# x loaded into the accumulator, the bias as the first table's initial content, and the bounds of the parts spread by TensorE

## The diff under test

x is loaded straight into `xb_sb`, the accumulator, which VectorE and ScalarE now read too; POOL's four additions of the bias are gone, and POOL instead copies the bias seven times into `b_rows`, with which the first table is filled in place of zeros. The bounds no longer go to DRAM and back: VectorE multiplies them into six diagonal matrices, and TensorE multiplies a matrix of ones with these, so that every partition has all bounds in PSUM. Their reductions move from the first to the second part. The negated means and the addition of epsilon move from VectorE to ScalarE, whose roots come ahead of h. SyncE's issues are put in another order, one group's edges are loaded later, ScalarE fills the second table two quads earlier, and VectorE scales the first quad of the last part before the places of the first turn.

```diff
@@ -110,11 +109,13 @@
         area_x = sb("area_x", [P, NT * F], F32)
         area_h = sb("area_h", [P, NT * F], F32)
         area_g = sb("area_g", [P, NT * F], F32)
-        x_sb = area_x[:].rearrange("p (t f) -> p t f", f=F)
         h_sb = area_h[:].rearrange("p (t f) -> p t f", f=F)
         g_sb = area_g[:].rearrange("p (t f) -> p t f", f=F)
         xb_sb = sb("xb_sb", [P, NT, F], F32)
+        x_sb = xb_sb
         b_sb = sb("b_sb", [P, F], F32)
+        b_rows = sb("b_rows", [P, 7, F], F32)
+        eps = sb("eps", [P, 1], F32)
         wx_sb = sb("wx_sb", [F, F], F32)
         we_sb = sb("we_sb", [P, F], F32)
         stats = sb("stats", [P, NT, 6], F32)
...
@@ -194,6 +195,9 @@
         Ms_ps = bank("Ms_ps")
         Ys_ps = bank("Ys_ps")
         rank_ps = R_ps[0:1, 3 * 512 - P:3 * 512]
+        ends_ps = [TC_ps[:, 0:3 * P], R_ps[:, 2 * 512:2 * 512 + 3 * P]]
+        diag = area_x[:, 0:6 * P].rearrange("p (a c) -> p a c", c=P)
+        ones_f = area_x[:, 6 * P:7 * P]
         hT_ps = [R_ps[:, 0:512], R_ps[:, 512:1024]]
         g_ps = [Mr_ps, Or_ps, Ms_ps, Ys_ps]
         G_BANKS = len(g_ps)
...
@@ -404,23 +408,16 @@
 
             load_redges(0, 0)
             load_edges(0, 0)
+            sp.wait_ge(zeros_set, 1)
+            sp.dma_start(g_dram[NP:NP + P, :], zeros[:, 0:F]).then_inc(g_out, 16)
+            load_edge_weights()
+            load_edges(1, 1)
+            load_redges(1, 1)
             sp.wait_ge(by_chunk_set, 1)
             sp.dma_start(src_dram.rearrange("(g c) -> g c", c=2 * GROUP), src_by_chunk.rearrange("g r c -> g (r c)")).then_inc(by_chunk_out, 16)
-            sp.wait_ge(ends_set, 2)
-            for a in range(2):
-                sp.dma_start(ends_dram[a, 0:P].unsqueeze(1), ends[:, a, 0:1]).then_inc(ends_out, 16)
-                sp.dma_start(ends_dram[a, P:P + NG].rearrange("(p r) -> p r", r=2), ends[0:HALF_NG, a, 1:3]).then_inc(ends_out, 16)
-            sp.wait_ge(zeros_set, 1)
-            sp.dma_start(g_dram[NP:NP + P, :], zeros[:, 0:F]).then_inc(g_out, 16)
-            sp.wait_ge(ends_out, 64)
-            sp.dma_start(ends_bc[:].rearrange("p a g -> p (a g)"), ends_dram.rearrange("a g -> (a g)").partition_broadcast(P)).then_inc(ends_in, 16)
-            load_edge_weights()
-            load_edges(1, 1)
             sp.wait_ge(by_chunk_out, 16)
             load_sources(0, 0)
             load_sources(1, 1)
-            load_redges(1, 1)
-            load_edges(2, 2)
             for i in range(4):
                 sp.wait_ge(g_set, min(-(-cuts[i + 1] // QUAD), QUADS))
                 sp.dma_start(all_at(g_dram, cuts[i], cuts[i + 1]), g_sb[:, cuts[i]:cuts[i + 1], :]).then_inc(g_early_out if i < 2 else g_out, 16)
...
@@ -491,13 +488,26 @@
             act.wait_ge(zeros_set, 1)
             act.dma_start(w_last[None, 0:PAD], zeros[0:1, 0:PAD]).then_inc(w_out, 16)
 
-            def clear_table(r):
+            def start_table(r):
+
+                if r == 0:
+                    act.wait_ge(b_rows_set, 1)
+                    flat = tables[r].rearrange("n f -> (n f)").rearrange("(p h c) -> p h c", p=P, h=NT // 7)
+                    act.dma_start(flat, b_rows[:].rearrange("p t f -> p (t f)").unsqueeze(1).to_broadcast([P, NT // 7, 7 * F])).then_inc(table_set[r], 16)
+                    return
                 flat = tables[r].rearrange("n f -> (n f)").rearrange("(p h c) -> p h c", p=P, h=8)
                 act.dma_start(flat, zeros[:].unsqueeze(1).to_broadcast([P, 8, ZCOL])).then_inc(table_set[r], 16)
 
+            def roots(i):
+
+                t0, t1 = cuts[i], cuts[i + 1]
+                act.wait_ge(mean_set, i + 1)
+                act.activation(minus_mean[:, t0:t1], mv[:, t0:t1, 0], ACT.Copy, scale=-1.0).then_inc(minus_set, 1)
+                act.activation(sigma[:, t0:t1], mv[:, t0:t1, 1], ACT.Sqrt, bias=eps[:, 0:1]).then_inc(sigma_set, 1)
+
             def make_h(q):
                 t0, t1 = q * QUAD, min(q * QUAD + QUAD, NT)
-                act.wait_ge(mean_set, part_of(q) + 1)
+                act.wait_ge(minus_set, part_of(q) + 1)
                 for t in range(t0, t1):
                     last = act.activation(h_sb[:, t, :], x_sb[:, t, :], ACT.Relu, bias=minus_mean[:, t:t + 1])
                 last.then_inc(h_set, 1)
...
@@ -509,25 +519,21 @@
                     act.wait_ge(g_ready, q - 1)
                 act.copy(hT_sb[:, q % 2, 0:n, :], hT_ps[q % 2][:, 0:n * P].rearrange("p (t c) -> p t c", c=P)).then_inc(hT_set, 1)
 
-            def roots(i):
-                act.wait_ge(var_set, i + 1)
-                act.sqrt(sigma[:, cuts[i]:cuts[i + 1]], var_eps[:, cuts[i]:cuts[i + 1]]).then_inc(sigma_set, 1)
-
             for q in range(QUADS):
                 first, last = starts_part(q), q == QUADS - 1 or starts_part(q + 1)
-                make_h(q)
                 if first:
                     roots(part_of(q))
-                else:
+                make_h(q)
+                if not first:
                     copy_hT(q - 1)
                 if last:
                     copy_hT(q)
                 if q == 1:
-                    clear_table(0)
-                if q == 4:
-                    clear_table(1)
+                    start_table(0)
+                if q == 2:
+                    start_table(1)
                 if q == 9:
-                    clear_table(2)
+                    start_table(2)
 
             def scale(g, es, xs):
                 act.wait_ge(X_set, g + 1)
...
@@ -657,16 +664,11 @@
                 last.then_inc(consts_made if i < 2 else const_set, 1)
 
             pool.wait_ge(b_in, 16)
-            for i in range(4):
-                if i == 1:
-                    pool.wait_ge(src_in, 48)
-                    for r in range(2):
-                        last = pool.tensor_copy(src_by_chunk[:, r, :].rearrange("g (k j) -> g k j", k=CH), src_g[:, r, :].rearrange("g (j k) -> g k j", k=CH))
-                    last.then_inc(by_chunk_set, 1)
-                pool.wait_ge(x_in[i], loads_x(i))
-                t0, t1 = cuts[i], cuts[i + 1]
-                last = pool.tensor_tensor(xb_sb[:, t0:t1, :], x_sb[:, t0:t1, :], b_sb[:].unsqueeze(1).to_broadcast([P, t1 - t0, F]), ALU.add)
-            last.then_inc(x_bias_set, 1)
+            pool.tensor_copy(b_rows[:], b_sb[:].unsqueeze(1).to_broadcast([P, 7, F])).then_inc(b_rows_set, 1)
+            pool.wait_ge(src_in, 48)
+            for r in range(2):
+                last = pool.tensor_copy(src_by_chunk[:, r, :].rearrange("g (k j) -> g k j", k=CH), src_g[:, r, :].rearrange("g (j k) -> g k j", k=CH))
+            last.then_inc(by_chunk_set, 1)
 
             bound = pool.alloc_register("last_row")
             in_main = [True]
...
@@ -747,17 +751,31 @@
                 dve.tensor_scalar(turns_n[:], wider_n[:, 0:1], 1.0, None, ALU.add)
                 small(dve.tensor_scalar(passes_s[:], wider_n[:, 1:2], 1.0, None, ALU.add))
 
-            def normalize(i):
+            def spread_ends():
+
+                dve.wait_ge(dst_in, 64)
+                for a, op in enumerate((ALU.min, ALU.max)):
+                    dve.tensor_reduce(ends[:, a, 0:1], dst_r[:], AX.X, op)
+                    last = dve.tensor_reduce(ends[0:HALF_NG, a, 1:3], dst_s[:], AX.X, op)
+                small(last)
+                dve.tensor_copy(ends_f[:, :, 0:1], ends[:, :, 0:1])
+                small(dve.tensor_copy(ends_f[0:HALF_NG, :, 1:3], ends[0:HALF_NG, :, 1:3]))
+                dve.tensor_tensor(diag[:], ident[:].unsqueeze(1).to_broadcast([P, 6, P]),
+                                  ends_f[:].rearrange("p a c -> p (a c)").unsqueeze(2).to_broadcast([P, 6, P]), ALU.mult).then_inc(diag_set, 1)
+
+            def reciprocals(i):
                 dve.wait_ge(sigma_set, i + 1)
                 small(dve.reciprocal(rstd[:, cuts[i]:cuts[i + 1]], sigma[:, cuts[i]:cuts[i + 1]]))
-                for q in range(QUADS):
-                    if part_of(q) != i:
-                        continue
-                    n = min(QUAD, NT - q * QUAD)
-                    t0 = q * QUAD
-                    dve.wait_ge(g_ready, q + 1)
-                    dve.tensor_tensor(g_sb[:, t0:t0 + n, :], g_ps[q % G_BANKS][:, 0:n * P].rearrange("p (t c) -> p t c", c=P),
-                                      rstd[:, t0:t0 + n].unsqueeze(2).to_broadcast([P, n, F]), ALU.mult).then_inc(g_set, 1)
+
+            def normalize(q):
+                n = min(QUAD, NT - q * QUAD)
+                t0 = q * QUAD
+                dve.wait_ge(g_ready, q + 1)
+                dve.tensor_tensor(g_sb[:, t0:t0 + n, :], g_ps[q % G_BANKS][:, 0:n * P].rearrange("p (t c) -> p t c", c=P),
+                                  rstd[:, t0:t0 + n].unsqueeze(2).to_broadcast([P, n, F]), ALU.mult).then_inc(g_set, 1)
+
+            def quads_of(i):
+                return [q for q in range(QUADS) if part_of(q) == i]
 
             for i in range(4):
                 dve.wait_ge(x_in[i], loads_x(i))
...
@@ -767,17 +785,13 @@
                 small(last)
```

(50 more changed lines are left out.)

## The program it belongs to

```python
h = jnp.maximum(_layernorm(x, axis=-1), 0.0)
# _L0_gnn_ref(h, row=src, col=dst, norm=edge_weight, edge_attr, W, b):
msg_x = norm[:, None] * h[col]
agg = jax.ops.segment_sum(msg_x, row, num_segments=N_NODES)
msg_e = norm[:, None] * edge_attr
agg_e = jax.ops.segment_sum(msg_e, row, num_segments=N_NODES)
out = jnp.concatenate([agg, agg_e], axis=1) @ W + b
x = x + out
```

## Baseline

| | us |
|---|---|
| time, median of 3 runs (lowest to highest) | 2072.11 (2068.8 to 2074.93) |
| the profiled execution's own time | 2078.99 |
| its span in the profile | 2077.1 |
| busy: PE / DVE / ACT / POOL | 1737.6 / 1775.3 / 1085.2 / 1660.6 |
| mean share of DMA engines busy, 0 to 20, 20 to 40, 40 to 60, 60 to 80 us | 0.90, 0.57, 1.04, 0.76 |
| first indirect DMA of POOL (line 691) starts | 88.19 |

### One profiled run, no edit

How to read it: one execution, slowest core, us unless ns; L and a number is a source line. 1 busy time by engine, 2 the same in 40 slices (tenths; PEclk the granted TensorE clock), 3 DMA queues, 4 the chain that set the end, 5 groups by cost and what they waited for, 6 DMA issues and landing times.

```text
span 2077.1 us, 44348 instructions
## 1 busy us (share of the span) xinstructions
PE 1737.6 (84%) x14437; PEld 1541.0 (74%) x14437; DVE 1775.3 (85%) x4543; ACT 1085.2 (52%) x2584; POOL 1660.6 (80%) x999
## 2 busy tenths in 40 slices
PE   3588888888888898888888888888898888889871
PEld 2477777877777787777777877777787777778761
DVE  7689888888888898888888888888888888888754
ACT  3455555555555555555555555555555555555520
POOL 4288888888888888888888888888888888888881
PEclk9799999999999999999999999999999999999975
DMA  8755555555555555555555555555555555555437
GB/s 224 237 93 93 83 85 90 76 90 86 82 84 92 82 85 85 84 92 83 83 85 90 76 93 85 83 91 83 82 77 93 83 83 94 82 75 86 56 35 255
DMA packets 302226, 196.94 MB, mean 95 GB/s; under 512 B 111012, under 2 KB 268981, under 8 KB 301480
## 3 DMA queue, kind: packets, MB, share of 16 engines
q0 software_dynamic: 139968, 63.11, 32.7%
q1 hardware_dynamic: 157132, 116.60, 21.1%
q10 hardware_dynamic: 4890, 14.29, 1.9%
HBM read 114.20 MB, written 80.31 MB: 94 GB/s over the span
## 4 chain that ended last, share of the span: by engine, by line
PE 49%; DVE 20%; DMA 11%; issue 10%; POOL 7%; ACT 1%; SPq 1%; ACTq 0%; POOLq 0%; DVEq 0%
PE Mr_ps L1101 14%; PE Or_ps L1111 12%; DMA table<-area_g,index 9%; DVE area_x L865 8%; PE R_ps L1078 7%; POOL table L691 7%; PE Ys_ps L1053 6%; PE Ms_ps L1043 6%; DVE OH L851 2%; PE TC_ps L1092 2%; DVE xb_sb L873 2%; DVE area_x L856 2%; DVE rank L837 1%; DVE area_g L793 1%; DMA area_g<-table 1%
## 5 line engine op out<-in xcount | busy, mean ns | idle before, releaser
L691 POOL DMA_INDIRECT table<-area_g,index x972 | 1636.8, 1684 | 359.6 <-issue 222.2
L1101 PE MATMUL Mr_ps<-area_x 125*128 125x128 f32 x3136 | 471.9, 289 | 207.4 <-DVE area_x L865 204.2
L1101 PEld LDWEIGHTS Mr_ps<-area_x 125*128 125x128 f32 x3136 | 391.9, 193 | 304.4 <-DVE area_x L865 291.1
L873 DVE TENSOR_TENSOR xb_sb<-xb_sb,Or_ps 128x384 f32<-128x384 f32 (+1 forms) x480 | 281.8, 587 | 233.3 <-PE Or_ps L1111 229.6
L1111 PE MATMUL Or_ps<-G_r,area_x 128*128 128x128 f32 x3136 | 446.4, 281 | 16.1 <-DVE xb_sb L873 16.1
L865 DVE SCALAR_TENSOR_TENSOR area_x<-ramp,area_x 125x128 f32<-125x128 f32 x1568 | 451.7, 346 | 0.0
L1078 PE MATMUL R_ps<-OH,pay 128*101 128x512 bf16 (+1 forms) x1920 | 439.4, 337 | 3.2 <-DVE OH L851 2.4
L578 ACT COPY area_x<-Mr_ps 128x384 f32<-128x384 f32 (+1 forms) x480 | 244.1, 508 | 337.1 <-PE Mr_ps L1101 330.8
L1111 PEld LDWEIGHTS Or_ps<-G_r,area_x 128*128 128x128 f32 x3136 | 393.5, 194 | 18.6 <-issue 18.6
L851 DVE TENSOR_SCALAR OH<-wide,pos,valid 128x1226 bf16<-128x1226 f16 x640 | 391.3, 612 | 0.1
L549 ACT COPY area_g<-Ys_ps 128x387 f32<-128x387 f32 x324 | 156.3, 482 | 400.4 <-DMA table<-area_g,index 318.8
(11 more groups left out here) (114 smaller groups left out, 1017.6 us busy)
## 6 DMA issues: line engine op xcount, KB each, us to landing
src_bc<-src_by_chunk_rows SPq DMA_DIRECT2D x162, 384.0 KB
ea_s<-in_edge_attr_dram SPq DMA_DIRECT2D x162, 96.0 KB
table<-area_g,index POOLq DMA_INDIRECT x972
ea_r<-in_edge_attr_dram SPq DMA_DIRECT2D x32, 320.0 KB
table<-zeros ACTq DMA_DIRECT2D x3, 3136.0 KB, 15.5
G_s<-g_rows SPq DMA_DIRECT2D x162, 32.0 KB, 3.6
area_h<-table SPq DMA_DIRECT2D x7, 448.0 KB, 8.2
area_x<-table SPq DMA_DIRECT2D x7, 448.0 KB, 9.3
```

The costliest lines, as they stand in the source:

```text
L691: pool.indirect_dma_start(tables[r], bass.IndirectOffsetOnAxis(index[:, s, k:k + 1], 0), rows[:, s, k, 0:F], None, bounds_check=bound, oob ...
L873: dve.tensor_tensor(xb_sb[:, h0:h0 + k, :], xb_sb[:, h0:h0 + k, :], Or_ps[:, 0:k * P].rearrange("p (k c) -> p k c", c=P), ALU.add).then_in ...
L1101: last = pe.matmul(Mr_ps[:, i * P:(i + 1) * P], XT[0:SLOTS, (par + s) % 2, h0 + i - HIS[s], 0:P], LW[0:SLOTS, (par + 1 + j) % 2, i, :], st ...
```

## Measured

Run time went down by 0.67%.

The changed kernel took 2058.05 us (median of 8 runs, 2051.1 to 2065.49) against 2073.47 us before (median of 8, 2068.52 to 2076.06): ratio 0.9933, 95% interval 0.9914 to 0.9951; 15.4 us by the medians, some 14 us by the ratio. The span of the profiled execution is 2057.7 us instead of 2077.1.

The account below looks back on a forecast made before the run. DMA traffic ahead of the loop was taken as the limit: 47 us of work from 20 us, ending near 67, some eight deferrable. First windows near 65, 13 us earlier: 2072.1 - 13 = 2059 us, range 2051 to 2067.

Parts of the forecast that it names:

- the loop and the final sum would keep their length: Main loop and final sum: length unchanged, so the gain is what the loop's start moves, 13 us.
- Two waits hold the start: Ahead of the loop: VectorE's 12.34 us negation beside POOL's additions, and SyncE's bounds broadcast only at 35.46; the change removes both.
- Blocked, not busy: VectorE's 12-column negation of the means, 12.34 us beside POOL's additions: taken for blocked without them.
- VectorE ready near 51 us instead of 60.97: VectorE's preparation before the loop: about 10 us earlier, near 51 instead of 60.97.
- The new bounds code: New bounds code and its product on VectorE: some 2 us more than the old reductions.
- SyncE free near 37 us: SyncE's queue before the loop: free near 37, stores of g following the products, the last issued near 50, not about 62.
- What limits it is traffic: DMA engines, 20 to 80 us: 47 us of work, packed ending near 67; some eight need not precede the windows' loads.
- strongest way to the other side: Earlier table fills crowd loads and stores of g; last store lands as late, time stays 2070 us; same 0.12.

## Afterwards

### Why the prediction was right, and which of its steps were not

The main cause of the measured gain is that the bounds no longer go through DRAM. With the change complete but the bounds sent through DRAM again, the ratio to the kernel before was 1.0011 (interval 0.9993 to 1.0029): no gain was left. With the bounds on TensorE and POOL's additions put back, about half of it was there (0.9967, interval 0.9953 to 0.9982); the other half came only with the additions removed as well. With the change complete but SyncE's transfers in their old order, the ratio was 0.9938, as good as the change's own 0.9933. The smaller parts of the change (means and roots on ScalarE, the second table filled earlier) were not undone alone, and the bounds' trip was not taken out of the kernel before with nothing else changed.

*Where the time went.* The prediction said that the loop and the final sum would keep their length and that the gain is what the loop's start moves: 13 us, from first windows at 77.92 to near 65 us, 2059 us in all. The windows went out at 63.88 us, 14.0 us earlier, and the time was 2058.05 us. This step held.

*Two waits hold the start.* The prediction named VectorE's negation of the means, 12.34 us long beside POOL's additions, and SyncE's wait for the bounds' stores (8.6 us), with 23 transfers behind it in the queue, and let the change remove both, without saying what each is worth alone. Both are real, but they don't weigh the same. With the additions alone removed from the kernel before, VectorE had the first three parts of g at 43.55 us instead of 52.16, and the kernel gained nothing (1.0006, interval 0.9989 to 1.0024). With the additions alone put back into the changed kernel, the windows came 6.2 us later than with the change complete and still 7.9 us earlier than before. So the additions only count once the bounds' trip is gone.

*Blocked, not busy.* Held. A negation of 12 columns took 12.34 us beside the additions and 1.42 without, and most of these 1.42 lay beside POOL's casts of the source indices: a negation of 16 columns with POOL idle took 0.17. With the additions put back into the changed kernel, a cast of two columns stood for 12.22 us while POOL's three additions took 12.58. The Trainium skill, page "SBUF — State Buffer", section "SBUF: two separate sides", describes a port pair that VectorE and GpSimd lock exclusively, the loser blocking fully. The trace agrees with the blocking. The page has the lock held for one instruction; here VectorE stood across three additions in a row, and the measurement decides.

*VectorE ready near 51 us instead of 60.97.* Half held. The last product of g ended at 50.10 instead of 60.16. But the instruction that had ended at 60.97, the last before the first equality matrix, ended at 54.37, behind a wait of 3.37 us for the by-chunk rows (source indices that POOL reorders, stored to DRAM and read back), which the prediction had left out. The new bounds code was put at some 2 us and took 2.7 (two casts and a product of 0.38, 0.15 and 2.18 us). The product was that long beside POOL's casts, and 0.96 us in the changed kernel with SyncE's old order, where POOL was done before it.

*SyncE free near 37 us.* Missed. SyncE was through its loads at 37.1 us, but the store of the by-chunk rows stands behind them now, and SyncE then waited 7.4 us for it, which the sum had left out. The four stores of g went out from 47.22 to 53.22 us and not up to about 50. What this wait cost by itself no run shows; with the old order put back, where it was 4.2 us, the stores of g started at 50.22 and the windows went out at 64.15.

*What limits it is traffic.* Partly. The DMA engines were full from 20 to about 62 us (shares of 1.04 and 0.99). The prediction reckoned 47 us of work from 20 us on, to end near 67, and took some eight us off for the third table's fill. But the change leaves this fill ahead of the stores of g: it was issued at 42.22 and landed 14.1 us later, before the last store of g. The work was less instead, some 42 us from 20 to 62 us, at a mean share of 1.01. And 67 less eight is 59: for the six us from there to 65 the prediction gives no row. That 65 came within 1.1 us of the measured 63.88 is therefore in part luck: the fill that was not put off and the by-chunk wait stood against less work and quicker landings of the stores (9.2 us instead of 12.2 for the second part of g, 11.1 instead of 15.6 for the last). Nor does traffic set the time alone: with the third fill moved behind the stores of g the windows went out only 3.6 us earlier, the first indirect DMA 1.0 us earlier, and the time (ratio 0.9941) could not be told from the change's, as the moved fill then ran beside the loop's first loads.

*Why a freed VectorE alone gave nothing.* It frees ScalarE too, whose fills of the tables then run beside the bounds' small stores: with the additions alone removed, SyncE waited 16.6 us for these instead of 8.6. With the fills moved later in that kernel the wait was 7.7 us, which shows the fills to be the cause; but then the same fills ran beside the 23 loads that SyncE issues ahead of the stores of g, which took 26.4 us, and the time stayed (0.9993). In that kernel the list started at 37.45 us, behind the trip; without the trip, in the changed kernel with SyncE's old order, the same list started at 24.54 us.

The prediction's strongest way to the other side was that the earlier fills would crowd out what follows and the time stay at 2070 us. This happened in both kernels in which the fills came early and the bounds still went through DRAM (1.0006 and 1.0011), though there the fills ran beside the bounds' stores, which the prediction does not name, and not only beside the loads and the stores of g.

### What to carry to other kernels

A queue that issues in program order passes a wait on to everything behind it: look there not for how long a transfer takes but for which one everyone stands behind, and take a round trip through DRAM out of it first. Here it was one of four stores of some 600 bytes each. Freeing a second engine paid only after that, and what it freed (the fills) slowed the trip that was left. When two waits overlap, undo each alone before saying what either is worth.

### What the runs showed of the hardware

- Four stores of 128 and 81 rows, of 4 and 8 bytes a row, slow what runs beside them. While they and the fills shared the DMA engines (27 to 49 us, the additions alone removed), the engines were 0.99 busy at 167 GB/s; right after, 1.03 busy at 407 GB/s. In the changed kernel with SyncE's old order, where the same fills ran without these stores, they were 1.04 busy at 405 GB/s (24 to 40 us). The Trainium skill, page "DMA: Bandwidth & Descriptors", section "Specifications", says that below 512 B a transfer turns into a read-modify-write and misses line rate. The traces agree that such stores take engine time out of proportion to their bytes; by which mechanism, no run here shows.
- An issue on SyncE's queue took 0.43 us among the loop's first loads (share 0.57 from 82 to 95 us of the kernel before) and 1.15 us on average over the 23 loads behind the bounds' broadcast, with the additions removed and the fills moved beside these loads (share 1.02). A full share alone does not do it: at 27 us of the changed kernel, with a share of 1.03, two took 0.42 and 0.48 us.
- Not every VectorE instruction was held by POOL: beside POOL's casts reductions of 1.74 us kept their length, while a product of 768 columns took 2.18 us instead of 0.96. Beside POOL's additions the negation and the two-column cast waited for POOL to end.
